# Unpadded buckets in a four-layer graph network on one core: the two last edge passes step over pairs of 512 sorted places and a bucket

## The chip, the core and the metric

The kernel runs on one core of one Trainium2 chip. The engines that matter here are TensorE (matmuls; PE in the rows, PEld for its weight loads), VectorE (DVE), ScalarE (ACT), GpSimd (POOL) and SyncE (SP). SP issues plain DMAs; POOL issues the indirect DMAs, which gather or scatter 128 rows each by a column of row numbers. The metric is the device time of one execution, in microseconds (us), lower is better.

## The reference, cut to what matters

There are N = 12500 nodes with 64 features and E = 200000 edges, sorted by `dst`. Four graph layers follow one another, each with a residual and a layer norm. The change touches the last two. They sum over edges in the other direction, into `src`, so that the order of the edges in memory is of no use to them:

```python
edge_index = jnp.stack([src, dst])
x = _layernorm(x + L0(x, src, dst, ...))            # sums into dst
x = _layernorm(x + L1(x, edge_attr_4, ...))         # sums, minima, maxima into dst
# layer 2: row = src, col = dst
alpha = edge_weight[:, None] * (concat([x[row], x[col]]) @ weight)
out   = segment_sum(alpha, row) / max(counts, 1) + bias
x = _layernorm(x + out)
# layer 3: edge_row = src, edge_col = dst
agg = segment_sum(x[dst] * edge_weight[:, None], src)
x = _layernorm(x + agg @ W + b)
```

## The kernel before, in words

Nodes lie in 98 tiles of 128 (`NT` = 98). The program runs phase after phase, with a barrier between them: `prepare`, `pass_gin` and `node_gin` (layer 0), `messages_pna`, `pass_pna`, `node_pna_out`, `node_pna_gru` (layer 1), `pass_scatter`, `pass_sum`, `node_sums` (layer 2), `pass_gather`, `node_sums` (layer 3).

A pass over edges goes in batches of four tiles of 128 edges, eight batches to a round (`rounds`: a hardware loop whose body is eight `tick`s). `STEPS` = 1664 tiles of 128 edges make `NB` = 416 batches and 52 rounds.

**Sorting by source.** The 98 tiles of source nodes are the buckets. `pass_gin` counts, beside its own work, how many edges of each bucket lie on each partition; `Starts.places` turns these counts into the first place of each bucket, rounded up so that every bucket begins at a multiple of 128 places. `pass_scatter` computes for each edge its place, and writes a sentence of 68 numbers (the weighted row of x[dst], weight, 1, row number of dst, number of src within its tile) into the table `scattered` in DRAM with indirect DMAs on POOL. Places that no edge takes must read as zeros; `pass_gin` writes them on SP's queue (17 DMAs, line 425), in the shadow of its own gathers. `Starts.store` leaves a list that says to which bucket each tile of 128 places belongs.

**pass_sum** reads the table back, two batches per DMA (line 1479). For a batch q, four 128x128 matrices of zeros and ones are made (does place p's source equal node n?): two on VectorE (line 1538), two on POOL (line 1492). TensorE multiplies each by its 128 sentences into a piece of PSUM of its own (line 1505, four matmuls, which are eight instructions in fp32), and VectorE adds the four pieces one after the other into `sums`, each at the tile that the list names (line 1545). The comparisons for batch q wait for the matmuls of batch q-2 (two buffers), the matmuls of q wait for both comparisons and for the sums of q-2, and VectorE does the sums of q-2 in the same tick as the comparisons of q. The addresses of the sums are numbers in registers: once in each round, VectorE loads 32 of them from SBUF (`round_tiles`, line 375; its first and its last, shorter load are lines 377 and 379). ScalarE keeps weight, row number and source of each place for the last pass (lines 1517 to 1519).

**pass_gather** walks the same 416 batches. VectorE copies four columns of row numbers into `slots` (line 1593), POOL gathers 4 x 128 rows of x by them (line 363, called from line 1567) into a ring of eight batches, VectorE makes four matrices (line 1598: equal source, times weight), TensorE multiplies (line 1578), and VectorE adds four pieces to `sums` (line 1609), with four tile numbers loaded into registers in every tick (line 1603).

Of the kernel before, what the change touches and what calls it, by code (L numbers as in the profile page):

```python
# [19 lines left out]
I32 = mybir.dt.int32  # L20
U8 = mybir.dt.uint8
# [4 lines left out]
P = 128  # L26
# [26 lines left out]
TABLE = STEPS + -(-(STEPS * P - E) // P)  # L53
# [6 lines left out]
FILLS = 17  # L60
ZERO = TABLE * SENT // (4 * FILLS)
assert ZERO * 4 * FILLS == TABLE * SENT

# [29 lines left out]
def rounds(eng, tick, behind, between=None):  # L93

    ahead = -(-behind // ROUND) if behind > ROUND else 1
    for b in range(ahead * ROUND):
        tick(b // ROUND * ROUND, b % ROUND)
    if between is not None:
        between()
    with eng.Fori(ahead, ROUNDS) as r:  # L100
        base = r * ROUND
        for b in range(ROUND):
            tick(base, b)
    for b in range(behind):
        tick(NB, b)


def live(base, b, lag):

    return not isinstance(base, int) or 0 <= base + b - lag < NB  # L110
# [38 lines left out]
def prepare(nc, s, A):  # L149
# [31 lines left out]
    with nc.Block() as block:  # L181
# [66 lines left out]
        def _(dve):  # L248
# [10 lines left out]
            v.memset(s.zeros, 0.0)  # L259
# [110 lines left out]
def round_tiles(eng, regs, list_row, base, b, lag, top, width):  # L370


    if b == 0:
        if not isinstance(base, int):
            eng.load(regs, list_row[0:1, bass.ds((base - lag) * B4, ROUND * B4)])
        elif base == 0:
            eng.load(regs[lag * B4:], list_row[0:1, 0:(ROUND - lag) * B4])
        else:
            eng.load(regs[0:lag * B4], list_row[0:1, (base - lag) * B4:base * B4])
    if live(base, b, lag):  # L380
        return [eng.snap(eng.snap(j, min_val=0, max_val=top) * width) for j in regs[b * B4:(b + 1) * B4]]


# [5 lines left out]
def pass_gin(nc, s, A):  # L389
# [13 lines left out]
    bucket_col, src_rel_col, dst_row_col = (ar.f32(STEPS) for _ in range(3))  # L403
# [3 lines left out]
    tiles_spread, column_work, columns_ready, saved, cleared, counted = (  # L407
        s.sem("gin_" + n) for n in ("tiles_spread", "column_work", "columns_ready", "saved", "cleared", "counted"))
# [4 lines left out]
    with nc.Block() as block:  # L413
# [6 lines left out]
        def _(sp):  # L420
            sp.dma_start(tile_i, s.tile_list.partition_broadcast(P)).then_inc(tiles_spread, 16)
            rows_of = s.scattered.rearrange("(p t) f -> p (t f)", p=P)
# [5 lines left out]
            for n, t in enumerate((s.weight_col, bucket_col, src_rel_col, dst_row_col)):  # L428
                sp.dma_start(s.saved_cols[:, n * STEPS:(n + 1) * STEPS], t).then_inc(saved, 16)
            sp.wait_ge(cleared, 16 * FILLS)  # L430
# [18 lines left out]
        def _(dve):  # L449
# [7 lines left out]
            def columns():  # L457

                v.tensor_scalar(low_i, s.feature_row, P - 1, None, ALU.bitwise_and)
                done(v.tensor_scalar(high_i, s.feature_row, 7, None, ALU.logical_shift_right))  # L460
                v.tensor_copy(src_rel_col, low_i)
                v.tensor_copy(high, high_i)
                done(v.tensor_scalar(inside, s.rel_col[:, :], 0.0, None, ALU.is_ge))
                v.scalar_tensor_tensor(out=s.message_row[:, :], in0=src_rel_col, scalar=float(NTP), in1=high,
# [8 lines left out]
                v.scalar_tensor_tensor(out=dst_row_col, in0=s.rel_col[:, :], scalar=float(NTP), in1=tile_f,  # L473
                                       op0=ALU.mult, op1=ALU.add).then_inc(columns_ready, 1)
# [33 lines left out]
class Starts:  # L508

    def __init__(self, s, wk, total, before):
# [3 lines left out]
        self.total_i, self.ones_row = wk.i32(NT), wk.f32(NT)  # L516
# [1290 lines left out]
```

## Time and profile before

| what | value |
|---|---|
| median of 3 runs | 10744.25 us (10734.9 to 10751.86) |
| the profiled execution: its own time | 10763.78 us |
| its span, first to last instruction | 10762.0 us |
| mean granted TensorE clock | 0.61 of full speed |
| PE / PEld / DVE / ACT / POOL busy | 55% / 47% / 54% / 14% / 65% of the span |
| DMA packets, bytes | 432423, 508.46 MB |

A row of the trace gives a start, a duration, the engine, the line of the kernel, the operation and, in brackets, how long the engine had been idle before it and what ended that. DVEq, SPq and the like are the sequencers of these engines, which handle registers and waits; a row of theirs is not busy time. "issue" names idle time in which the engine waited for nothing that the trace shows. Some stretches of the trace lack records.

### The profile page before, as it was taken

To read this page: it belongs to the slowest core of one execution; us is meant where nothing else is said; L and a number is where in the kernel's file an instruction comes from. 1 tells how busy PE (TensorE), PEld (TensorE's weight loads), DVE (VectorE), ACT (ScalarE), POOL (GpSimd) and SP (SyncE) were. 2 spreads that over 40 slices of the span, in tenths; PEclk is the share of its full clock that TensorE was granted. 3 is DMA by queue.
4 is the path that set the end of the run, shared out by engine and by line. 5 is a ranking of instruction groups with operands and counts; after the bars stand their busy time and mean duration, and the time that the engine had idled before them with its cause. 6 is when DMAs were issued, how large, how long until landed. Compare 5 with 4: busy or idle time off the path is not lost. (4 is left out here: it accounts for less than half of the span.)

```text
span 10762.0 us, 152824 instructions
## 1 busy us (share of the span) xinstructions
PE 5954.8 (55%) x28786; PEld 5101.5 (47%) x28787; DVE 5766.7 (54%) x19865; ACT 1470.5 (14%) x5251; POOL 6979.1 (65%) x7510
## 2 busy tenths in 40 slices
PE   2333333366999999986333333336666533333335
PEld 2333333345777777776333333336666433333334
DVE  5444444424777777777655555544444444444442
ACT  0000000012444444443000000000000000000001
POOL 4777777732777777741777777764444377777772
PEclk5555555556999999997555555555555555555555
DMA  4111121201222222211111111111111011111113
GB/s 133 53 58 60 57 62 52 65 14 42 53 53 53 53 53 53 53 43 31 53 53 53 53 53 53 53 48 50 50 50 50 23 27 27 27 27 27 27 27 21
DMA packets 432423, 508.46 MB, mean 47 GB/s; under 512 B 155819, under 2 KB 283612, under 8 KB 431736
## 3 DMA queue, kind: packets, MB, share of 16 engines
q0 software_dynamic: 214864, 230.46, 10.0%
q1 hardware_dynamic: 214293, 274.28, 8.8%
q10 hardware_dynamic: 3218, 3.20, 0.1%
q8 instruction: 17, 0.28, 0.0%
q14 instruction: 31, 0.25, 0.0%
HBM read 359.50 MB, written 147.90 MB: 47 GB/s over the span
## 5 line engine op out<-in xcount | busy, mean ns | idle before, releaser
L1359 POOL DMA_INDIRECT scattered<-work x1664 | 1626.2, 977 | 841.3 <-issue 505.7
L363 POOL DMA_INDIRECT work<-message_table,work x1664 | 1603.7, 964 | 823.8 <-issue 505.9
L363 POOL DMA_INDIRECT work<-in_x_dram,work x1664 | 1641.4, 986 | 553.8 <-issue 409.9
L363 POOL DMA_INDIRECT work<-x_saved,work x1664 | 1572.6, 945 | 656.8 <-issue 398.9
L443 PE MATMUL psum<-work 128*128 128x65 f32 x3328 | 813.6, 424 | 1347.6 <-DMA work<-in_x_dram,work 1294.6
L1578 PE MATMUL psum<-work 128*128 128x64 f32 x3328 | 817.5, 428 | 1330.7 <-DVE work L1598 706.2
L1388 PE MATMUL psum<-X,work 128*128 x3328 | 817.5, 425 | 1325.3 <-DVE work L1426 1275.6
L443 PEld LDWEIGHTS psum<-work 128*128 128x128 f32 x3328 | 740.3, 328 | 1421.0 <-issue 1293.7
L1578 PEld LDWEIGHTS psum<-work 128*128 128x128 f32 x3328 | 741.6, 328 | 1406.7 <-issue 1362.4
L1388 PEld LDWEIGHTS psum<-X,work 128*128 128x128 f32 x3328 | 741.5, 328 | 1401.4 <-issue 1401.4
L500 DVE TENSOR_TENSOR arena<-psum,arena 128x65 f32 x1664 | 375.3, 226 | 1225.1 <-PE psum L443 1034.2
L1505 PE MATMUL psum<-work 128*128 128x66 f32 x3328 | 766.4, 425 | 452.4 <-DVE arena L1545 381.5
L1609 DVE TENSOR_TENSOR arena<-psum,arena 128x64 f32 x1664 | 373.6, 225 | 1152.3 <-PE psum L1578 971.2
L1505 PEld LDWEIGHTS psum<-work 128*128 128x128 f32 x3328 | 726.5, 329 | 492.3 <-DVE arena L1545 428.6
L1492 POOL TENSOR_SCALAR work<-iota_row,work 128x128 f32<-128x128 f32 x832 | 521.3, 636 | 648.6 <-PE psum L1505 637.1
L990 DVE TENSOR_TENSOR arena<-psum,arena 128x256 f32 x1664 | 689.6, 414 | 230.6 <-issue 227.0
L903 PE MATMUL psum<-work 128*128 128x256 f32 x3328 | 793.8, 382 | 2.0 <-ACT work L946 2.0
L903 PEld LDWEIGHTS psum<-work 128*128 128x128 f32 x3328 | 601.9, 191 | 76.1 <-issue 7.5
L1408 DVE SCALAR_TENSOR_TENSOR work<-work,counter 128x99 f32<-128x99 bf16 x1664 | 529.8, 318 | 157.7 <-DVE arena L1441 53.3
L946 ACT ACTIVATE work<-psum,last_col 128x128 f32<-128x128 f32 x1664 | 474.4, 368 | 475.8 <-PE psum L911 475.7
L1426 DVE TENSOR_TENSOR work<-psum,work 128x260 f32<-128x260 f32 x416 | 178.1, 428 | 664.8 <-ACT work L1374 664.8
L1015 DVE TENSOR_TENSOR_SCAN work<-work,psum 128x512 f32<-128x512 bf16 x416 | 529.1, 1272 | 0.1
(256 smaller groups left out, 9201.1 us busy)
## 6 DMA issues: line engine op xcount, KB each, us to landing
scattered<-work SPq DMA_DIRECT2D x17, 3532.0 KB
work<-scattered SPq DMA_DIRECT2D x208, 272.0 KB, 2.7
work<-reset_rows SPq DMA_DIRECT2D x416, 128.0 KB, 2.9
work<-rel_rows SPq DMA_DIRECT2D x416, 128.0 KB, 3.1
work<-in_x_dram,work POOLq DMA_INDIRECT x1664, 2.4
work<-message_table,work POOLq DMA_INDIRECT x1664, 2.4
scattered<-work POOLq DMA_INDIRECT x1664, 2.2
work<-x_saved,work POOLq DMA_INDIRECT x1664, 2.4
```

What stands on the lines that cost most here:

```text
L363: pool.indirect_dma_start(ring_rows(b % RING, i), None, table, bass.IndirectOffsetOnAxis(ap=slots[:, b, i:i + 1], axis=0)).then_inc(landed ...
L443: m = nc.tensor.matmul(o[:, i * C1:(i + 1) * C1], onehot[:, b % 2, i, :], ring[:, b % RING, i, :], start=True, stop=True)
L903: m = nc.tensor.matmul(s.bank(PART + b % 2 * 2, 2)[:, i * W4:(i + 1) * W4], onehot[:, (b - 4) % 4, i, :], parts[:, (b - 4) % 4, i, C:5 * C ...
L946: m = nc.scalar.activation(parts[:, (b - 3) % 4, i, 3 * C:5 * C], s.bank(BACK)[:, i * P:(i + 1) * P], ACT.Copy, scale=s.last_col[:, bass.d ...
L990: v.tensor_tensor(to, s.bank(PART + b % 2 * 2, 2)[:, i * W4:(i + 1) * W4], to, ALU.add).then_inc(added, 1)
L1015: v.tensor_tensor_scan(running[:, r2 % 2, :], resets[:, r2 % 4, :], s.bank(TURN), running[:, (r2 + 1) % 2, B4 * P - 1:B4 * P], ALU.add, AL ...
L1359: pool.indirect_dma_start(s.scattered, bass.IndirectOffsetOnAxis(ap=at, axis=0), rows[:, b, i, :], None).then_inc(sent[b], 16)
L1388: m = nc.tensor.matmul(s.bank(X_BANK + b % 2)[:, i * C1:(i + 1) * C1], spread[:, b % 2, i, :], s.X[:, bass.ds(tiles[i], C1)], start=True, ...
L1408: v.scalar_tensor_tensor(out=found, in0=bucket_row, scalar=at, in1=counter, op0=ALU.is_equal, op1=ALU.mult, accum_out=place[:, b * B4 + i: ...
L1492: m = nc.gpsimd.tensor_scalar(onehot[:, b % 2, i], s.iota_row[:, :], ring[:, b // 2, b % 2 * B4 + i, TAG + 1:SENT], None, ALU.is_equal)
L1505: m = nc.tensor.matmul(s.bank(PART + b % 2)[:, i * F:(i + 1) * F], onehot[:, b % 2, i, :], ring[:, b // 2, b % 2 * B4 + i, 0:F], start=Tru ...
L1578: m = nc.tensor.matmul(s.bank(PART + b % 2)[:, i * C:(i + 1) * C], onehot[:, b % 2, i, :], ring[:, b % RING, i, 0:C], start=True, stop=True)
```

## The change

Buckets follow one another without gaps: the first place of a bucket is the number of edges in the buckets before it. So 200000 edges take `GROUPS_E` = 391 groups of 512 places (`BATCH`), and only the end of the last group is empty. A group may now hold the end of one bucket and the beginning of the next. A step is a pair of a group and a bucket that has places in it; in order, there are at most 391 + 98 - 1 = 488 of them (`PAIRS`), and always 488 are run. `Starts` writes three lists for them: `pair_tile` (four times the group of a step), `pair_bucket`, and `pair_last` (for a group, how many steps are done when it is done with).

The number of the source that a sentence carries is now that of the whole graph, so that a comparison adds 128 times the bucket to the row 0 to 127 before it compares (two operations in one instruction, two operands per partition). Edges outside a tile get a source that no node has, and row number 0. The clearing of the table is gone.

`pass_sum` has 488 steps with one DMA of 512 places each. In a step, three comparisons are on VectorE and one is on POOL, which is given its addend by ScalarE (`first`); the four matmuls accumulate into one piece of PSUM, and one sum follows. VectorE, ScalarE and SP each load one number into a register in each step.

`pass_gather` gathers 391 groups. The weighting moves from the matrices to the gathered rows, on ScalarE, which also copies the row numbers into `slots`; SP counts which groups are done with. TensorE and VectorE go through the 488 steps: one register load per step on TensorE, two on VectorE, four comparisons, four accumulating matmuls, one sum.

```diff
 def rounds(eng, tick, behind, between=None, total=NB):
...
 # pass_gin, SP
-            for k in range(FILLS):
-                sp.wait_ge(part_ready, (k + 1) * (NB // (FILLS + 2)))
-                sp.dma_start(rows_of[:, 4 * k * ZERO:4 * (k + 1) * ZERO].rearrange("p (n m) -> p n m", m=ZERO),
-                             s.zeros.unsqueeze(1).broadcast_to((P, 4, ZERO))).then_inc(cleared, 16)
...
 # pass_gin, VectorE, columns()
+                v.tensor_scalar(src_col, s.feature_row, OUTSIDE, None, ALU.add)
...
+                v.scalar_tensor_tensor(out=src_col, in0=inside, scalar=-float(OUTSIDE), in1=src_col,
+                                       op0=ALU.mult, op1=ALU.add)
...
+                v.tensor_tensor(dst_row_col, dst_row_col, inside, ALU.mult).then_inc(columns_ready, 1)
...
 # pass_scatter, VectorE
-                    v.tensor_copy(place_i, place[:, half]).then_inc(map_work, HALF)
-                    v.tensor_scalar(lane_i, place_i, P - 1, None, ALU.bitwise_and).then_inc(map_work, HALF)
-                    v.tensor_scalar(tile_i, place_i, 7, None, ALU.logical_shift_right).then_inc(map_work, HALF)
-                    v.scalar_tensor_tensor(out=place_col[:, bass.ds(base * B4 + half.start, HALF * B4)], in0=lane_i,
-                                           scalar=float(TABLE), in1=tile_i, op0=ALU.mult, op1=ALU.add).then_inc(map_work, HALF)
+                    v.tensor_copy(place_col[:, bass.ds(base * B4 + half.start, HALF * B4)], place[:, half]).then_inc(mapped, HALF)
...
 # pass_sum, SP
+                sp.load([at], s.pair_tile[0:1, bass.ds(q, 1)])
+                sp.reg_alu(group, at, 2, ALU.logical_shift_right)
...
+                sp.dma_start(ring[:, b].rearrange("p t f -> p (t f)"),
+                             places[:, bass.ds(of, 1), :].rearrange("p g n -> p (g n)")).then_inc(landed[b], 16)
 # POOL
-    HERE = 2
-                for i in range(HERE, B4):
-                    m = nc.gpsimd.tensor_scalar(onehot[:, b % 2, i], s.iota_row[:, :],
-                                                ring[:, b // 2, b % 2 * B4 + i, TAG + 1:SENT], None, ALU.is_equal)
+    HERE = 3
+                pool.wait_ge(first_ready, q + 1)
+                for i in range(HERE, B4):
+                    m = nc.gpsimd.tensor_scalar(onehot[:, b % 2, i], s.iota_row[:, :], first[:, b:b + 1],
+                                                ring[:, b, i, TAG + 1:SENT], ALU.add, ALU.is_equal)
 # TensorE
-                    m = nc.tensor.matmul(s.bank(PART + b % 2)[:, i * F:(i + 1) * F], onehot[:, b % 2, i, :],
-                                         ring[:, b // 2, b % 2 * B4 + i, 0:F], start=True, stop=True)
+                    m = nc.tensor.matmul(s.bank(PART + b % 2)[:, 0:F], onehot[:, b % 2, i, :], ring[:, b, i, 0:F],
+                                         start=i == 0, stop=i == B4 - 1)
 # ScalarE
+                act.load([at], s.pair_tile[0:1, bass.ds(q, 1)])
+                nc.scalar.copy(first[:, b:b + 1], s.pair_first[:, bass.ds(q, 1)]).then_inc(first_ready, 1)
...
 # pass_gather, POOL
+                pool.wait_ge(slots_ready, base + (b + 1))
+                wait(pool, freed, base + (b - RING + 1))
...
+            rounds(pool, tick, 0, total=GROUPS_E)
 # ScalarE
+                    nc.scalar.copy(slots[:, b, :], s.sorted_dst[:, steps4(base, b)]).then_inc(slots_ready, 1)
...
+                        m = nc.scalar.activation(ring[:, r, i, 0:C], ring[:, r, i, 0:C], ACT.Copy, scale=s.sorted_weight[:, at])
 # TensorE
+                pe.load([at], s.pair_tile[0:1, bass.ds(q, 1)])
...
+                pe.wait_ge(weighted, pe.snap(group, min_val=0, max_val=GROUPS_E - 1) + 1)
 # VectorE
+                    dve.load([tile], s.pair_tile[0:1, bass.ds(q, 1)])
...
+                        m = v.tensor_scalar(onehot[:, b % 2, i], s.iota_row[:, :], s.pair_first[:, bass.ds(q, 1)],
+                                            s.sorted_src[:, bass.ds(n + i, 1)], ALU.add, ALU.is_equal)
...
+                    dve.load([offset], s.pair_offset[0:1, bass.ds(base + (b - 2), 1)])
...
+                    v.tensor_tensor(to, s.bank(PART + b % 2)[:, 0:C], to, ALU.add).then_inc(added, 1)
```

VectorE in the loop of `pass_sum`: before, the first tick of a round. L375 loads the 32 tile numbers, L1538 are the comparisons, L1545 the sums; rows called ISA or REGISTER_ALU compute addresses and hold waits.

```order
L375 TENSOR_LOAD arena
L381 ISA
L1532 ISA
L1538 TENSOR_SCALAR work<-iota_row,work 128x128
L1543 REGISTER_ALU
L1545 ISA
L1545 TENSOR_TENSOR arena<-psum,arena 128x66
L1538 TENSOR_SCALAR work<-iota_row,work 128x128
L1543 REGISTER_ALU
L1545 ISA
L1545 TENSOR_TENSOR arena<-psum,arena 128x66
L1543 REGISTER_ALU
```

Now, one tick of the loop; every tick has these rows. L1535 loads one number, L1541 are the comparisons, L1547 is the sum.

```order
L1535 ISA
L1535 TENSOR_LOAD arena
L1536 ISA
L1541 ISA
L1541 TENSOR_SCALAR work<-iota_row,arena,work 128x128 x3
L1547 ISA
L1547 TENSOR_TENSOR arena<-psum,arena 128x66
```

The load stood once in eight ticks, and stands now in each of them, ahead of the comparisons; of four sums in a tick one is left, and the comparisons are three in a row.

POOL in `pass_gather`: before, the start of the loop and its first tick; L100 is the loop, L116 the waits, L363 the four indirect DMAs of a batch.

```order
L100 UNCONDITIONAL_BRANCH
L100 ISA
L116 ISA
L363 DMA work<-x_saved,work 128x65 x4
L116 REGISTER_ALU
```

Now, the same place; L102 is the loop, L118 and L1577 are the waits, L1581 the indirect DMAs of a group.

```order
L102 UNCONDITIONAL_BRANCH
L102 ISA
L118 REGISTER_ALU
L1581 DMA work<-x_saved,work 128x65 x4
L1577 REGISTER_ALU
```

A tick of POOL has the same DMAs and as many address rows as before; what moved is that its loop ends after 391 ticks, not 416, and what it waits for comes from ScalarE (slots) and SP (freed groups), not from VectorE.

## Rows read from the trace of the kernel before

**Rows 1.** Page part 2: busy tenths in 40 slices of the span; granted clock.

```profile
POOL 4777777732777777741777777764444377777772
PEclk5555555556999999997555555555555555555555
```

**Rows 2.** Three lines by source: min/median/max ns, then first and last start.

```profile
L1505 PE MATMUL psum<-work x3328: 420/422/481, 7200.9 to 8356.7; 128*128 128x66 f32 x196
L1359 POOL DMA_INDIRECT scattered<-work x1664: 965/969/1355, 5051.9 to 7184.0; - x185
L363 POOL DMA_INDIRECT work<-x_saved,work x1664: 940/944/1063, 8504.8 to 10583.3; - x185
```

**Rows 3.** Timeline of VectorE in pass_sum at the start of a round.

```profile
7624.43 0.28 DVE L1538 TENSOR_SCALAR work<-iota_row,work 128x128 f32<-128x128 f32 x1 [7.78 <-issue]
7624.76 0.23 DVE L1545 TENSOR_TENSOR arena<-psum,arena 128x66 f32 x1
...
7625.13 0.97 DVE L1545 TENSOR_TENSOR arena<-psum,arena 128x66 f32 x3
7626.16 0.29 DVE L1538 TENSOR_SCALAR work<-iota_row,work 128x128 f32<-128x128 f32 x1
```

**Rows 4.** Timeline of TensorE in pass_sum, one round: weight loads and matmuls.

```profile
7603.76 3.49 PEld L1505 LDWEIGHTS psum<-work 128*128 128x128 f32 x16 [7.67 <-DVE arena L1545]
7603.76 14.92 PE L1505 MATMUL psum<-work 128*128 128x66 f32 x64 [7.48 <-DVE arena L1545]
...
7607.49 3.49 PEld L1505 LDWEIGHTS psum<-work 128*128 128x128 f32 x16 [0.24 <-DVE arena L1545]
```

**Rows 5.** Register loads on VectorE, by source: 24, 32, 8 and 4 numbers.

```profile
L377 DVEq TENSOR_LOAD <-arena x1: 5350/5350/5350, 7193.7 to 7193.7; - x1
L375 DVEq TENSOR_LOAD <-arena x51: 7106/7109/7130, 7213.8 to 8333.0; - x51
L379 DVEq TENSOR_LOAD <-arena x1: 1832/1832/1832, 8355.0 to 8355.0; - x1
L1603 DVEq TENSOR_LOAD <-arena x416: 944/948/962, 8504.2 to 10604.4; - x139
```

**Rows 6.** POOL's comparisons in pass_sum by source; VectorE's in pass_gather, timeline.

```profile
L1492 POOL TENSOR_SCALAR work<-iota_row,work x832: 590/600/705, 7196.5 to 8354.3; 128x128 f32<-128x128 f32 x167
9504.76 1.12 DVE L1598 TENSOR_SCALAR work<-iota_row,arena 128x128 f32<-128x128 f32 x4
```

**Rows 7.** Timeline of the end of pass_gather.

```profile
10601.14 1.97 PE L1578 MATMUL psum<-work 128*128 128x64 f32 x8 [4.99 <-DMA work<-x_saved,work]
...
10607.54 1.78 PEld L1578 LDWEIGHTS psum<-work 128*128 128x128 f32 x8 [4.62 <-issue]
10607.55 1.97 PE L1578 MATMUL psum<-work 128*128 128x64 f32 x8 [4.43 <-DMA work<-x_saved,work]
10609.66 1.33 DVE L1609 TENSOR_TENSOR arena<-psum,arena 128x64 f32 x4 [5.07 <-PE psum L1578]
```

**Rows 8.** Timeline of the start of pass_gather.

```profile
8498.56 5.39 DVE L1586 MEMSET arena<- 128x6400 f32 x1 [5.96 <-issue]
8503.87 0.53 DVE L1593 COPY work<-arena 128x4 int32<-128x4 int32 x7
```

**Rows 9.** Windows: busy us (instructions) of PE, PEld, DVE, ACT, POOL; clock; DMA.

```profile
2530.00:2550.00 20.00, 20.00 (x80) 16.18 (x79) 4.72 (x14) 5.08 (x12) 0.00 (x0) 0.50 0.14 59
4780.00:4800.00 20.00, 20.00 (x154) 20.00 (x153) 17.09 (x48) 11.04 (x25) 0.00 (x0) 1.00 0.00 0
```

**Rows 10.** pass_gin: POOL's gathers in two windows, with and without clearing; timeline of `columns`.

```profile
1340.00:1440.00 100.00, 76.23 (x79) 0.50 0.21 61
2140.00:2240.00 100.00, 76.37 (x78) 0.50 0.12 26
...
155.43 1.03 DVE L463 TENSOR_SCALAR arena<-rel_col 128x1664 f32<-128x1664 f32 x1
...
156.49 1.89 DVE L464 SCALAR_TENSOR_TENSOR message_row<-arena 128x1664 int32<-128x1664 f32 x1
```

More of the change, by code:

```diff
@@ L90, in i32, with rounds @@
         return self.f32(n).bitcast(I32)
-def rounds(eng, tick, behind, between=None):
+def rounds(eng, tick, behind, between=None, total=NB):
     ahead = -(-behind // ROUND) if behind > ROUND else 1
+    whole = total // ROUND
     for b in range(ahead * ROUND):
@@ L99, in rounds @@
         between()
[L100 removed]
+    with eng.Fori(ahead, whole) as r:
         base = r * ROUND
@@ L103, in rounds, with live @@
             tick(base, b)
[L104 to L110, printed above, removed]
+    for b in range(total - whole * ROUND + behind):
+        tick((whole + b // ROUND) * ROUND, b % ROUND)
+def live(base, b, lag, total=NB):
+    return not isinstance(base, int) or 0 <= base + b - lag < total
 def wait(eng, sem, value):
@@ L547, in places @@
-        done(v.tensor_scalar(counter[:, NT:BUCKETS], self.before[:, NT:BUCKETS], float(STEPS * P), None, ALU.add))
-    def store(self, nc, sp):
-        sp.wait_ge(self.list_ready, 1)
-        with nc.allow_non_contiguous_dma(reason="one number for each 128 places"):
-            sp.dma_start(self.s.sorted_list.rearrange("(c p) -> p c", p=P), self.of_tile_i).then_inc(self.list_stored, 16)
-        sp.wait_ge(self.list_stored, 16)
+        done(v.tensor_copy(self.counts, self.total[:, 0:NT]))
+        done(v.tensor_tensor_scan(self.upto, self.ones_row, self.counts, 0.0, ALU.mult, ALU.add))
@@ new lines, in places @@
+        for c in range(n):
+            done(v.tensor_scalar(self.compare, self.step, self.s.tile_no[:, c:c + 1], 0.0, ALU.is_lt, ALU.add,
+                                     accum_out=self.bucket[:, c:c + 1]))
+        for c in range(n):
+            done(v.tensor_scalar(self.compare, self.group, self.s.tile_no[:, c:c + 1], 0.0, ALU.is_le, ALU.add,
+                                     accum_out=self.ended[:, c:c + 1]))
+        v.tensor_tensor(counter[:, 0:NT], self.counts, self.before[:, 0:NT], ALU.add)
@@ new lines, in places @@
+        done(v.tensor_tensor(self.first, numbers, self.bucket, ALU.subtract))
+        v.tensor_tensor(self.ended, numbers, self.ended, ALU.add)
+        v.tensor_scalar(self.lists_i[:, 0, :], self.first, float(B4), None, ALU.mult)
+        done(v.tensor_copy(self.lists_i[:, 1, :], self.bucket))
+        done(v.tensor_scalar(self.lists_i[:, 2, :], self.ended, 1.0, None, ALU.add))
+        v.engine_nop().then_inc(self.lists_ready, 1)
+    def store(self, nc, sp):
+        sp.wait_ge(self.lists_ready, 1)
+        with nc.allow_non_contiguous_dma(reason="one number for each step"):
+            for k in range(3):
+                sp.dma_start(self.s.pair_lists[k].rearrange("(c p) -> p c", p=P), self.lists_i[:, k, :]).then_inc(self.lists_stored, 16)
+        sp.wait_ge(self.lists_stored, 16 * 3)
@@ L1572, in tick @@
+            tile, offset = dve.alloc_register("last_tile"), dve.alloc_register("last_offset")
             def tick(base, b):
                 q = base + b
-                pe.wait_ge(onehot_ready, q + 1)
-                pe.wait_ge(landed[b % RING], landings(base, b))
-                wait(pe, added, B4 * q)
-                for i in range(B4):
-                    m = nc.tensor.matmul(s.bank(PART + b % 2)[:, i * C:(i + 1) * C], onehot[:, b % 2, i, :],
-                                         ring[:, b % RING, i, 0:C], start=True, stop=True)
@@ L1614, in node_sums @@
+            rounds(dve, tick, 2, total=PAIRS)
+            dve.wait_ge(added, PAIRS + 1)
 def node_sums(nc, s, A, layer, out=None):
```

347 lines of the change are left out of this document (178 added, 169 removed).

## The prediction

> **What bounds the kernel now.** The page first: in most slices POOL is busy seven tenths and TensorE's clock stands at half of full speed [rows 1]. Those are the four passes in which POOL issues indirect DMAs; a gap of about 0.3 us follows each DMA, so that seven tenths is all that POOL gives. A dip from 7 to 4 marks `pass_sum`. The chain of waits on the page reaches back only into the last norm and says nothing of these passes, so I read each by its lines and timeline.
>
> In `pass_gather` the first DMA starts at 8504.8 and the last at 10583.3: 2078.5 us for 1663 intervals, 1.250 us each, of which a DMA takes 0.944 [rows 2]. POOL sets the pace of this pass: four DMAs are 5.0 us, while TensorE needs 1.97 us for a batch [rows 7].
>
> In `pass_sum` matmuls run from 7200.9 to 8356.7 [rows 2], 1155.8 us or 2.78 us a batch. TensorE is the longest engine in a batch: 16 weight loads take 3.49 us from the first to the last, and the next 16 come 3.73 us after them (7607.49 less 7603.76), so a batch costs 1.87 us in the middle of a round [rows 4]. The rest is one wait per round: TensorE idle for 7.67 us [rows 4], because VectorE had idled 7.78 us before its first comparison [rows 3], of which 7.11 is the load of 32 numbers into registers [rows 5]. Eight batches at 1.87 and one such wait are 22.4 us, and 52 rounds of it are 1167, close to what is measured.
>
> **The change, part by part.**
>
> *Steps of `pass_sum`.* There are 488 now, not 416, and the stop of 7.7 us in each round goes. What paces a step then? Three candidates.
>
> TensorE: the eight matmul instructions stay. Sixteen weight loads in a row take 3.49 us [rows 4] and eight alone 1.78 [rows 7], so eight behind eight others cost 1.71. So 1.71 is the floor at this clock and 1.87 is what the batch cost with today's handshake.
>
> VectorE: the loads of 4, 8, 24 and 32 numbers took 0.948, 1.832, 5.350 and 7.109 us [rows 5]. That is 0.22 us for each number and 0.07 for the instruction, on one line through all four, so one number is 0.29 us. A single load is not in the trace; its bounds are 0.22 and the 0.95 of four, and I take 0.29, by the line. Around it come waits and addresses: without any load VectorE pauses 0.06 us between two batches (7625.13 + 0.97 to 7626.16, [rows 3]), and around the long load 7.78 - 7.11 = 0.67. I take 0.5 for pause and load together, between 0.35 and 0.96. Three comparisons with two operands per partition: four of the last pass take 1.12 us together [rows 6], so three take about 0.86. One sum is 0.23 [rows 3]. Together 0.5 + 0.86 + 0.2 = 1.56 us: less than TensorE's 1.71.
>
> The handshake: comparisons of step q+1 start 0.14 us after the matmuls of q-1 end (10607.55 + 1.97 to 10609.66, [rows 7]); then 0.86 + 0.23 and some 0.06 until TensorE may start q+1. Two steps therefore need 1.97 + 0.14 + 1.15 = 3.26 us, 1.63 a step. POOL's one comparison is 0.60 with one operation [rows 6]; with two it lies between that and double, 1.20. Doubled, the same loop is 1.97 + 0.2 + 1.2 + 0.1 = 3.47, 1.74 a step: no more than TensorE's own time.
>
> All three lie close under TensorE. I take 1.76 us a step, nearer to 1.71 than to 1.87, since the two-buffer loop now holds one sum and not four. 488 x 1.76 = 859; against 1156 that is **-297 us**. Start and end of the pass stay. The loads of the table, 488 of half the size, keep eight slots of lead, some 14 us, and SP and ScalarE have little else; their one-number loads are costed like VectorE's.
>
> *Gathers.* 1564 DMAs instead of 1664: 100 x 1.250 = **-125 us**, if the 488 steps behind them keep up. POOL allows 391 x 5.0 / 488 = 4.0 us a step. VectorE's tick is 1.56 + 0.26 (a fourth comparison) + 0.29 (a second load) = 2.1 us; TensorE's load falls beside matmuls already issued. So they keep up by a factor of nearly two, also where two steps share a group. ScalarE's part, four scalings and a copy for a group, is hidden under the same 5.0 us.
>
> *Ends of that pass.* The last gather starts at 10583.3, but the last sum only at 10609.7 [rows 7]: TensorE waits for data there, and its batches come 6.4 us apart. These are tiles without an edge, in which every row number is 0: 200000 edges are 1563 tiles, half a tile lost in each bucket makes that about 1612, and 52 of the 1664 are empty. The change leaves 192 empty places. I expect 8 us from last gather to last sum, for 27: **-20 us**. At the start, VectorE clears `sums` for 5.39 us before it copies the first row numbers [rows 8]; ScalarE does that now with nothing ahead of it: **-5 us**.
>
> *`pass_gin`.* The 17 clearing DMAs cost nothing today: POOL is busy 76.2 of 100 us beside them and 76.4 behind them [rows 10]. So leaving them out gains nothing. The three operations that join `columns` cost about 1.0, 1.9 and 1.9 us by their neighbours [rows 10], and the pass waits for VectorE there: **+4 us**.
>
> *`pass_scatter`.* It is POOL's: 2132 us for 1663 intervals, 1.28 us each [rows 2]. The DMAs stay 1664. The operations taken off VectorE were hidden under them: 0. The lists (three for one) and the shorter chain in `Starts` I set at 0, within 3.
>
> The sum is -297 - 125 - 20 - 5 + 4 = -443. From the profiled execution's 10763.8 that gives 10321; the median of the runs lies 19.5 lower, so about **10300 us**.
>
> *A rule against this.* The lines of the loads say 0.29 us for one number. The Trainium skill says otherwise: "DMA: Bandwidth & Descriptors", in its section on latency and other measured facts, gives a register load a floor of about 600 ns. By it VectorE's tick would be an estimated 1.87 us and the pass an estimated 55 us longer, 10355. No load of fewer than four numbers here can show which holds; the four lengths lie on a line without a bend.
>
> **The rivals.**
>
> *The handshake paces `pass_sum`.* VectorE, ScalarE, SP, POOL and TensorE pass each other a step with little slack, and each has a load or wait that it did not have. With 1.9 to 2.2 us a step, say 2.05, the pass takes 1000, and the time is 10300 + 142 = 10440. For it: TensorE waits for three others in each step, and all estimates lie within 0.2 us of its own; a single load at two or three times the 0.29 us ends here too. Against: two buffers and eight slots of lead.
>
> *The clock rises.* With the stops gone TensorE works without a break in `pass_sum`. At full clock a matmul step would be about half, and VectorE's 1.56 would pace: 761 us, 10200. For it: the phase at 4780 is busy without a break and has clock 1.00 [rows 9]. Against: at 2530 TensorE is as busy, and the clock is 0.50 [rows 9]; and the 64 matmuls of a round, 14.9 us on end, do not raise it either [rows 4]. The rule of "TensorE: Matmul & The Clock Gate", in the Trainium skill's section on the clock gate, is that activity releases the throttle; the window at 2530 shows that a busy row alone is not that.
>
> *The steps pace `pass_gather`.* If comparisons, matmuls and sum followed one another without overlap, a step would be 0.5 + 1.12 + 1.97 + 0.3 + 0.5 = 4.4 to 4.5 us; 488 of them are 2196, for 1954 + 8 otherwise: about 10535. Two buffers speak against it.
>
> *Slower: the load of one number costs as much as that of four.* Then VectorE's tick in `pass_sum` is 0.95 + 0.67 + 0.86 + 0.23 = 2.7 us, with the long load's pause around it; 488 x 2.7 = 1318, 162 more than before, which eats the 146 that `pass_gather` gives: 10760, and more with any further cost. It decides from 2.67 us a step on, where 488 steps take the 1156 us of before and those 146.
>
> **How the numbers follow.** A difference of 0.2% is about what a measurement of this kernel can tell from none. My forecast has 0.62, its own range 10265 (1.71 us a step) to 10390 (1.87 us a step, and the 1.28 us of the scatter's DMAs for the gathers). The handshake has 0.20, the clock 0.08, the paced gather 0.05, the dear load 0.05. Faster is the first four, 0.95, less what I may have overlooked: 0.94. The last, by its own middle, is no change or slower: 0.02 and 0.04. The range leaves out the clock, the last two and the far end of the handshake, together under 0.2: 10230 to 10480.
>
> **What would show each step.** In the changed kernel's `pass_sum`, one-number loads near 0.29 us; weight loads without gaps, 1.7 to 1.8 us a step; clock 0.50; first to last matmul near 860 us. In `pass_gather`, POOL's DMAs 1.25 us apart to the end, nearly none of its idle time ended by ScalarE or SP, about 1954 us from first to last, and the last sum 8 us behind the last gather. I am wrong if VectorE's pause between ticks is over 0.8 us, if POOL waits for freed groups, or if its two-operation comparison takes over 1.3 us.

## Result and the profile after

The changed kernel takes **10250.9 us** (median of 4 runs, 10248.1 to 10254.6) beside 10748.1 for the kernel before (4 runs, 10734.9 to 10757.6): a ratio of 0.9537, 95% interval 0.9521 to 0.9552. Between the two profiled executions (10763.8 and 10254.6) lie 509 us, and they are found in these stretches:

| stretch | before, us | after, us | difference | predicted |
|---|---|---|---|---|
| `pass_gin`, its first gather to its last | 2147.2 | 2101.0 | -46 | +4 |
| last gather of `pass_gin` to last of `pass_pna` | 2427.5 | 2427.6 | +0.1 | 0 |
| last gather of `pass_pna` to first DMA of `pass_scatter` | 335.3 | 341.0 | +6 | 0 |
| `pass_scatter`, first to last DMA | 2132.1 | 2137.6 | +5 | 0 |
| last DMA of `pass_scatter` to first matmul of `pass_sum` | 16.9 | 17.3 | +0.4 | 0 |
| `pass_sum`, first to last matmul | 1155.8 | 832.7 | -323 | -297 |
| last matmul to first gather | 148.1 | 138.8 | -9 | -5 |
| `pass_gather`, first to last gather | 2078.5 | 1960.4 | -118 | -125 |
| last gather to the end | 178.7 | 154.6 | -24 | -20 |

The page of the changed kernel, part 2, to be held against [rows 1]:

```profile
PE   2333333347999999998533333333999644444446
POOL 4777777750777777771377777777555377777773
PEclk7555555555999999998655555555555555555555
```

`pass_sum` is now the last three slices in which TensorE reads 9 (the 9s of the middle are `pass_pna`, at full clock); its granted clock there is 0.5 of full speed, as before. Its lines by source, with those of the scatter and the last pass ([rows 2]); min/median/max ns, then first and last start:

```profile
L1505 PE MATMUL psum<-work x3904: 420/421/450, 7166.3 to 7999.0; 128*128 128x66 f32 x196
L1362 POOL DMA_INDIRECT scattered<-work x1664: 965/969/1206, 5011.4 to 7149.0; - x185
L1581 POOL DMA_INDIRECT work<-x_saved,work x1564: 940/944/6982, 8137.8 to 10098.2; - x196
```

Two steps in the middle of `pass_sum`, timeline ([rows 3, 4]), and 50 us of TensorE's weight loads:

```profile
7501.20 0.86 DVE L1541 TENSOR_SCALAR work<-iota_row,arena,work 128x128 f32<-128x128 f32 x3 [0.71 <-PE psum L1505]
...
7501.34 0.96 POOL L1492 TENSOR_SCALAR work<-iota_row,work 128x128 f32<-128x128 f32 x1 [0.74 <-PE psum L1505]
...
7501.97 0.22 DVE L1547 TENSOR_TENSOR arena<-psum,arena 128x66 f32 x1
...
7502.91 0.86 DVE L1541 TENSOR_SCALAR work<-iota_row,arena,work 128x128 f32<-128x128 f32 x3 [0.71 <-PE psum L1505]
...
7479.83 50.47 PEld L1505 LDWEIGHTS psum<-work 128*128 128x128 f32 x236
```

A step is 7502.91 - 7501.20 = 1.71 us. VectorE and POOL each wait 0.7 us in it for TensorE, and TensorE for nobody: 236 loads stand in one row without a gap.

The loads of one number, on the queues of VectorE, ScalarE, SP and TensorE ([rows 5]), and POOL's comparison with two operations ([rows 6]):

```profile
L1535 DVEq TENSOR_LOAD <-arena x488: 299/305/334, 7162.2 to 7997.9; - x163
L1516 ACTq TENSOR_LOAD <-arena x488: 272/278/489, 7158.3 to 7986.9; - x163
L1473 SPq TENSOR_LOAD <-arena x488: 262/268/484, 7158.3 to 7984.7; - x163
L1616 PEldq TENSOR_LOAD <-arena x488: 296/301/335, 8136.8 to 10097.6; - x163
L1492 POOL TENSOR_SCALAR work<-iota_row,work x488: 831/965/4540, 7161.6 to 7996.3; 128x128 f32<-128x128 f32 x163
```

Start and end of `pass_gather`, timeline ([rows 7, 8]):

```profile
8136.76 0.77 ACT L1600 COPY work<-arena 128x4 int32<-128x4 int32 x7 [12.60 <-PEq L1760]
8137.79 6.98 POOL L1581 DMA_INDIRECT work<-x_saved,work  x1 [140.56 <-ACT work L1600]
8138.19 5.56 DVE L1633 MEMSET arena<- 128x6600 f32 x1 [6.06 <-issue]
...
10098.23 0.94 POOL L1581 DMA_INDIRECT work<-x_saved,work  x1 [0.30 <-issue]
...
10104.43 0.23 DVE L1651 TENSOR_TENSOR arena<-psum,arena 128x64 f32 x1 [4.98 <-PE psum L1625]
```

The last sum comes 6.2 us behind the last gather, for 26.4 before. At the start the first gather lasts 6.98 us instead of 0.94: VectorE's memset of `sums` starts 0.4 us behind it, and the gather ends 1.0 us after the memset does.

### The profile page after: what moved, and what is told of

Its sections match the earlier page's. It is cut to its first block and busy times, and to the rows that moved or that the text cites. A ratio compares the mean times of both kernels' runs of the same rounds, so it can differ in the third digit from the quotient of the medians.

```text
span 10252.8 us, 166535 instructions
## 1 busy us (share of the span) xinstructions
PE 6149.4 (60%) x29938; PEld 5333.4 (52%) x29939; DVE 5447.6 (53%) x17705; ACT 2113.5 (21%) x8535; POOL 6797.1 (66%) x7066
## 5 line engine op out<-in xcount | busy, mean ns | idle before, releaser
L364 POOL DMA_INDIRECT work<-in_x_dram,work x1664 | 1595.1, 959 | 553.8 <-issue 399.3
L1581 POOL DMA_INDIRECT work<-x_saved,work x1564 | 1485.0, 950 | 616.9 <-issue 396.5
L1625 PE MATMUL psum<-work 128*128 x3904 | 935.9, 426 | 1067.5 <-ACT work L1606 1054.5
L1625 PEld LDWEIGHTS psum<-work 128*128 128x128 f32 x3904 | 862.7, 329 | 1140.8 <-issue 1140.8
L424 PEld LDWEIGHTS psum<-work 128*128 128x128 f32 x3328 | 741.0, 328 | 1374.0 <-issue 1350.3
L1643 DVE TENSOR_SCALAR work<-iota_row,arena 128x128 f32<-128x128 f32 x1952 | 551.8, 366 | 1296.9 <-PE psum L1625 1296.9
L1505 PE MATMUL psum<-work 128*128 128x66 f32 x3904 | 833.1, 421 | 62.9 <-POOL work L1492 62.9
L1505 PEld LDWEIGHTS psum<-work 128*128 128x128 f32 x3904 | 832.9, 333 | 63.0 <-DVE work L1541 63.0
L1606 ACT ACTIVATE work<-work,arena 128x64 f32<-128x64 f32 x1564 | 415.9, 337 | 1516.5 <-DMA work<-x_saved,work 1516.5
L1492 POOL TENSOR_SCALAR work<-iota_row,work 128x128 f32<-128x128 f32 x488 | 466.9, 957 | 380.3 <-PE psum L1505 368.7
L905 PEld LDWEIGHTS psum<-work 128*128 128x128 f32 x3328 | 600.0, 190 | 76.5 <-issue 7.5
L1541 DVE TENSOR_SCALAR work<-iota_row,arena,work 128x128 f32<-128x128 f32 x1464 | 422.9, 346 | 347.3 <-PE psum L1505 347.3
```

Source lines behind the costliest of these rows:

```text
L364: pool.indirect_dma_start(ring_rows(b % RING, i), None, table, bass.IndirectOffsetOnAxis(ap=slots[:, b, i:i + 1], axis=0)).then_inc(landed ...
L424: m = nc.tensor.matmul(o[:, i * C1:(i + 1) * C1], onehot[:, b % 2, i, :], ring[:, b % RING, i, :], start=True, stop=True)
L905: m = nc.tensor.matmul(s.bank(PART + b % 2 * 2, 2)[:, i * W4:(i + 1) * W4], onehot[:, (b - 4) % 4, i, :], parts[:, (b - 4) % 4, i, C:5 * C ...
L1492: m = nc.gpsimd.tensor_scalar(onehot[:, b % 2, i], s.iota_row[:, :], first[:, b:b + 1], ring[:, b, i, TAG + 1:SENT], ALU.add, ALU.is_equal)
L1505: m = nc.tensor.matmul(s.bank(PART + b % 2)[:, 0:F], onehot[:, b % 2, i, :], ring[:, b, i, 0:F], start=i == 0, stop=i == B4 - 1)
L1581: pool.indirect_dma_start(ring[:, b, i, :], None, table, bass.IndirectOffsetOnAxis(ap=slots[:, b, i:i + 1], axis=0)).then_inc(landed[b], 16)
```

## The experiments

All but three are edits of the changed kernel. Passes are told by first and last start of their lines, as in the table.

**All four comparisons on VectorE.** POOL's block and ScalarE's copy for it are left out.

```diff
-    HERE = 3
+    HERE = 4
-                pe.wait_ge(pool_ready, q + 1)
```

> The changed kernel with all four comparisons of a step of pass_sum on VectorE; POOL's block and ScalarE's copy for it are gone. Theory (TensorE's eight weight loads are the floor, 1.707 us a step): VectorE's four comparisons are 1.12 us, and two steps of the two-buffer loop take 1.97 + 0.14 + 1.12 + 0.06 = 3.3 us, 1.65 a step, still under the floor; the first to the last matmul stay at 833 us, and the time at 10251 within 0.1%. Rival (VectorE's tick paces as soon as a comparison is added): 1.12 + 0.22 + 0.30 for the load + 0.35 for waits and addresses is 2.0 us a step, 976 us, 143 us longer.

```profile
L1491 PE MATMUL psum<-work x3904: 421/421/478, 7148.4 to 8007.6; 128*128 128x66 f32 x196
```

`pass_sum` takes 859.2 us, 1.760 a step: 26.5 us more, and the time is 10267.2 (ratio 0.9557, 0.9541 to 0.9573). Neither theory: two steps take 2 x 1.76 = 3.52 us, not 3.3. In this trace the weight loads of a step never begin sooner than 0.25 us after its last comparison ends, and the next comparisons begin 0.15 us after the matmuls; the theory had 0.06 and 0.14 for these two. With the measured ones its sum gives 3.49. So the floor holds only just; one comparison more on VectorE and the handshake paces.

**Two comparisons on POOL, as before the change.**

```diff
-    HERE = 3
+    HERE = 2
```

> The changed kernel with two comparisons of a step on VectorE and two on POOL, as before the change. Theory (POOL's two-operation comparison is 0.957 us and lies in the two-buffer loop): two steps take 1.97 + 0.2 + 1.91 + 0.1 = 4.2 us, 2.1 a step; first to last matmul 1025 us, 192 longer. Rival (TensorE's floor hides POOL's second comparison as it hides the first): 833 us, no change.

```profile
L1505 PE MATMUL psum<-work x3904: 421/421/452, 7151.4 to 8143.0; 128*128 128x66 f32 x196
...
L1492 POOL TENSOR_SCALAR work<-iota_row,work x976: 781/788/4523, 7145.9 to 8140.6; 128x128 f32<-128x128 f32 x196
```

991.6 us, 2.03 a step, 10397 in all. The theory's mechanism; its size (1025) was 33 us too large, because only one of the two comparisons takes 0.957: of the 976, the half that begin while a comparison of VectorE runs take 0.96 us (median), the other half 0.785. The split three and one is worth 159 us of `pass_sum`.

**Eight numbers in each load.**

```diff
-                    dve.load([at], s.pair_offset[0:1, bass.ds(base + (b - 2), 1)])
+                    dve.load(ats, s.pair_offset[0:1, bass.ds(base + (b - 2), 8)])
```

> The changed kernel, but VectorE loads eight numbers in each step of pass_sum and uses one. Theory (a load costs its own duration on VectorE's sequencer, 1.83 us for eight, and today 0.75 us of a step are a wait for TensorE): 1.53 us more, of which 0.75 are absorbed, so 2.49 us a step, first to last matmul 1215 us, 382 longer. Rival (a load stops the whole tick, with a pause of 0.67 us around it as in the kernel before): 1.83 + 0.67 + 0.86 + 0.22 = 3.6 us a step, 1750 us, some 920 longer. Second rival (loads run beside the comparisons and sums and are hidden): no change.

```profile
L1505 PE MATMUL psum<-work x3904: 420/421/452, 7154.2 to 8278.7; 128*128 128x66 f32 x196
...
L1535 DVEq TENSOR_LOAD <-arena x488: 598/1841/1864, 7150.1 to 8278.7; - x163
```

1124.5 us, 2.30 a step, +292, where the theory had 382 and the rivals 920 and nothing. The theory's mechanism: a load costs its own time once VectorE's slack is used up. Its size was 90 us too large: of the 1.54 us more, 0.94 were absorbed and not the 0.75 seen as a wait.

**The kernel before with short loads**: four tiles in each tick instead of 32 in each round.

```diff
-                tiles = round_tiles(dve, js, s.sorted_tile, base, b, 2, NT, F)
+                    four = js[b * B4:(b + 1) * B4]
+                    dve.load(four, s.sorted_tile[0:1, steps4(base, b, 2)])
```

> The kernel before, but in pass_sum VectorE loads the four tiles of a batch in each tick, where it loaded 32 at the start of a round. Theory (the stop of 7.7 us a round is the load of 32 numbers, which no queue covers, while a short one is taken up beside comparisons and sums that wait in VectorE's queue): the stop goes and nothing comes in its place, 416 batches at 1.87 us, first to last matmul 778 us instead of 1156, 378 less. Rival (loads cost the same in whatever portions, 0.95 us a batch in line with the rest): 2.78 to 2.82 us a batch, 1156 to 1173 us, no gain.

```profile
L1505 PE MATMUL psum<-work x3328: 421/421/481, 7180.6 to 8341.1; 128*128 128x66 f32 x196
  DVE arena L1549: 755.7, 821
...
L1532 DVEq TENSOR_LOAD <-arena x416: 944/949/970, 7175.0 to 8341.9; - x139
```

1160.5 us where it had been 1155.8: the rival (1156 to 1173). (The second row is TensorE's idle time, in us and times, and what ended it: VectorE's sums.) The stop of a round was a price for each number, paid in one piece, and doing away with the stop alone brings nothing. The reason stands in VectorE's timeline of the kernel before, in the middle of a round: two batches back to back.

```profile
7628.27 0.28 DVE L1538 TENSOR_SCALAR work<-iota_row,work 128x128 f32<-128x128 f32 x1 [0.53 <-PE psum L1505]
...
7629.97 0.29 DVE L1538 TENSOR_SCALAR work<-iota_row,work 128x128 f32<-128x128 f32 x1
```

Its comparisons and four sums take 1.70 us a batch; with 0.95 for four numbers that is 2.65 of the 2.79 that a batch takes with short loads, so VectorE paces there. With the long load it is 8 x 1.70 + 7.11 = 20.7 us of the 22.2 of a round. In a step of the changed kernel the same engine has 0.31 for one number, 0.86 for three comparisons and 0.22 for one sum, 1.4 us, and TensorE's 1.71 paces. No run takes the fewer numbers and the fewer sums apart.

**Every row number 0 in `pass_gather`.** The right rows are left out of the sums.

```diff
-                    nc.scalar.copy(slots[:, b, :], s.sorted_dst[:, steps4(base, b)]).then_inc(slots_ready, 1)
+                    nc.scalar.activation(slots[:, b, :], s.sorted_dst[:, steps4(base, b)], ACT.Copy, scale=0.0)...
```

> The changed kernel, but all row numbers of pass_gather are 0, so that every gathered row is row 0 of the table (the right rows are left out). Theory (the late batches at the end of the kernel before were late because all 512 rows of a batch are one row): batches come 6.4 us apart, 391 of them take about 2500 us instead of 1960, and POOL waits for freed groups. Rival (they were late for another reason, the last batches of any pass are): first to last gather stay at 1960 us.

First to last gather take 2642.3 us (8124.9 to 10767.2), 6.76 a batch; POOL stands between batches, and waits there for ScalarE's row numbers, not for freed groups as expected:

```profile
9501.18 0.94 POOL L1581 DMA_INDIRECT work<-x_saved,work  x1 [0.30 <-issue]
9504.40 0.94 POOL L1581 DMA_INDIRECT work<-x_saved,work  x1 [2.28 <-ACT work L1600]
```

ScalarE, which also weights the rows, is held up by their landing. Time from issue to landing, here, in the changed kernel, and for the gathers of the kernel before from 10500 us on:

```profile
DMA to landing us min/median/max: 7.4/41.2/43.0
DMA to landing us min/median/max: 2.3/2.5/3.4
DMA to landing us min/median/max: 2.4/10.7/24.0
```

The theory holds: gathers that all read one row land late, and so did the last ones of the kernel before (none took over 3.7 us up to 10400), where by the program the places without an edge stand. The unpadded buckets leave 192 such places and not some 52 tiles of them.

**`pass_gin`: the clearing, put back and held back.** First the 17 DMAs in the changed kernel, then in the kernel before with `sp.wait_ge(part_ready, NB)` ahead of each and behind the writing of the columns, then the kernel before as it is.

```diff
+                sp.wait_ge(part_ready, (k + 1) * (NB // (FILLS + 2)))
+                sp.dma_start(rows_of[:, 4 * k * ZERO:4 * (k + 1) * ZERO]..., s.zeros...).then_inc(cleared, 16)
```

> The changed kernel with the 17 clearing DMAs of the kernel before put back into pass_gin, at the same places on SP (they clear a table that pass_scatter then fills whole). First to last gather of pass_gin took 2210.7 us before, and 2152.6 to 2164.6 in the five kernels with the changed pass_gin. Theory (the clearing cost the 46 to 58 us): back to 2200 to 2211 us, with some 200 gathers over 960 ns again. Rival (the other `columns` work or the phase of VectorE's comparison against POOL's gathers made the difference): it stays at 2150 to 2165 us, with 25 to 60 slow gathers.

> The kernel before, with its 17 clearing DMAs held back until the last batch of pass_gin has been multiplied; they then run after the pass's gathers, and the end of the pass gets longer by them. Theory (clearing beside the gathers costs): first to last gather of pass_gin falls from 2210.7 to 2150 to 2165 us. Rival (the change in `columns` or in phase made it): it stays near 2210 us.

> The kernel before, unchanged, profiled a second time. If the length of its pass_gin is its own, the gathers behind `columns` take 2147 us again, within 5, with over 200 over 960 ns; if it is a matter of the execution, as far down as the 2113 us that it took with the clearing held back.

From the pass's first gather to its last: 2119.3 us with the clearing put back, 2112.8 with it held back, and only **2105.7** for the unchanged kernel before in a second profile, where the first had shown 2147.2. (The expectations' 2210 counts 63 us more, with the DMAs ahead of it; by that count the first two are 2183 and 2176, between theory and rival in both.) The short-load kernel, whose `pass_gin` is that of before, took 2115.0. The changed `pass_gin` took 2101.0, 2091.2, 2088.1, 2090.6 and 2089.8 in five kernels. So against the second execution of the kernel before, 5 of the 46 us are left; the other 42 lie between two executions of one kernel, which may have been on two chips. Window 300 to 2200 of POOL (busy us, gathers, clock, DMA share, GB/s), first profile of before:

```profile
300.00:2200.00 1900.00, 1450.65 (x1475) 0.50 0.19 58
```

Second profile of before:

```profile
300.00:2200.00 1900.00, 1441.25 (x1506) 0.50 0.23 58
```

The changed kernel:

```profile
300.00:2200.00 1900.00, 1439.26 (x1512) 0.50 0.14 26
```

1900 us hold 1475, 1506 and 1512 gathers. What varies is how many gathers are slow: the gaps between them sum to 507 us in every one of these kernels. Behind the first 20 gathers, 216 took over 0.96 us in the first profile of before, 79 in the second, 46 in the changed kernel and 114 with the clearing put back; together they lost 64, 22, 15 and 34 us. All but at most one in each trace began while VectorE's comparison ran. One of them in the kernel with the clearing put back:

```profile
536.97 0.69 DVE L480 TENSOR_TENSOR work<-iota_row,rel_col 128x512 f32<-128x512 f32 x1
537.03 1.45 POOL L367 DMA_INDIRECT work<-in_x_dram,work  x1 [0.30 <-DVE work L476]
```

A gather that had begun before the comparison is not held, as here in the changed kernel:

```profile
533.28 0.94 POOL L364 DMA_INDIRECT work<-in_x_dram,work  x1 [0.30 <-DVE arena L486]
533.41 0.69 DVE L470 TENSOR_TENSOR work<-iota_row,rel_col 128x512 f32<-128x512 f32 x1
```

**The clearing with another comparison**: four operations with two operands per partition, which read one tensor.

```diff
-                    v.tensor_tensor(onehot[:, b % 2], s.iota_row[:, :]..., s.rel_col[:, steps4(base, b, lag)]..., ALU.is_equal)
+                    for i in range(B4):
+                        m = v.tensor_scalar(onehot[:, b % 2, i], s.iota_row[:, :],
+                                            s.rel_col[:, bass.ds((base + (b - lag)) * B4 + i, 1)], s.Xv[:, 0, C:C1],
+                                            ALU.is_equal, ALU.mult)
```

> The changed kernel with the 17 clearing DMAs put back and, beside that, pass_gin's comparison as four operations with two operands per partition. Theory (clearing costs nothing by itself: it delays the data, which moves VectorE's comparison to where it holds up a gather): with a comparison that doesn't hold POOL up, the gathers behind `columns` take 2086 to 2091 us as without clearing, and hardly any is over 960 ns. Rival (the clearing transfers themselves slow the gathers): 2115 to 2125 us, as with clearing and the old comparison (2119).

2089.4 us (143.0 to 2232.4), 10243 in all: the theory's time, on another chip than the 2119.3; on its own chip the kernel before took 2105.7 and, with short loads, 2115.0. The same place, then a gather that was held here too, and the window:

```profile
536.79 0.94 POOL L367 DMA_INDIRECT work<-in_x_dram,work  x1 [0.30 <-issue]
536.89 1.11 DVE L481 TENSOR_SCALAR work<-iota_row,rel_col,X 128x128 f32<-128x128 f32 x4
...
562.16 1.11 DVE L481 TENSOR_SCALAR work<-iota_row,rel_col,X 128x128 f32<-128x128 f32 x4
563.03 1.06 POOL L367 DMA_INDIRECT work<-in_x_dram,work  x1 [0.30 <-issue]
```

```profile
300.00:2200.00 1900.00, 1437.34 (x1519) 0.50 0.22 57
```

The transfers go on beside the gathers (57 GB/s) and cost next to nothing themselves: 2089.4 us with them, 2086.2 without them in the last run below. The new comparison holds gathers up as well, but for less: behind the first 20, 54 took over 0.96 us where the theory had hardly any, 52 of them begun while it ran; the longest took 1.07 us (1.47 with the old form), and all of them lost 4 us. In both forms a gather that begins with 0.15 to 0.20 us of the running instruction left loses about 0.05 us, and one with 0.20 to 0.25 left about 0.10; with 0.60 to 0.65 left, which only the long instruction has, it loses 0.50. So what these runs show is that a shorter instruction holds a gather less long. Whether it also matters that the old form reads two tensors is not shown: the old form cut into four was not run. Where the comparison falls against POOL's gathers differs with the kernel and the execution.

**Less of that work on VectorE.** First with `pass_pna`'s product and the memset of `pass_gather` too, then also `pass_scatter`'s comparison with a second operand.

```diff
-                    v.tensor_tensor(parts[:, r % 4, :, C:2 * C], u_sum, s.ew_col[...]..., ALU.mult).then_inc(u_ready, 1)
+                    for i in range(B4):
+                        m = v.tensor_scalar(parts[:, r % 4, i, C:2 * C], u_sum[:, i, :], s.ew_col[:, at], s.Xv[:, 0, C:C1],
+                                            ALU.mult, ALU.mult)
...
-            v.memset(sums, 0.0).then_inc(added, 1)
+                        nc.scalar.activation(sums..., s.iota_row[:, 0:F]..., ACT.Copy, scale=0.0).then_inc(added, 1)
```

> The changed kernel with three edits off VectorE's two-input operations: pass_gin's comparison as four operations with two operands per partition, pass_pna's product with the edge weight in the same form, and the zeroing of `sums` in pass_gather on ScalarE. Theory (an operation of VectorE that reads two tensors of SBUF, or fills a large one, holds up a POOL that is writing a gather; one with operands per partition doesn't): pass_gin loses its 23 to 59 gathers over 960 ns, 10 to 15 us; pass_pna its 410 gathers of over 1000 ns, 29 us; pass_gather's first gather takes 0.95 us and not 6.98, 6 us: together 45 to 50 us, about 10200. Rival (VectorE's tick grows by 0.4 us a batch and paces, or the slow gathers only move): same or slower, 10250 to 10350.

> The kernel before this one in the list (three edits), and pass_scatter's comparison against the lanes with a second operand per partition. Theory (as there): in pass_scatter the gathers that overlap this comparison lose about 20 us together, 10180. Rival (the comparison gets slower with the second operand and VectorE, which has the counting chain in that pass, paces): pass_scatter longer than 2136 us.

10476.5 (ratio 0.9736, 0.9719 to 0.9752) and 10479.0. `pass_pna` takes 2312.3 us where it had 2110.2. The product, in the first of the two:

```profile
L1010 DVE TENSOR_SCALAR work<-work,ew_col,X x1664: 300/308/547, 2551.9 to 4896.0; 128x64 f32<-128x64 f32 x185
```

It was one operation of 0.416 us. Four in a row take 0.97, and that pass's chain through VectorE had only a little room: the rival, but with 202 us more in that pass, well above the time it gave (10350 at most). `pass_scatter` got 8 us longer with the second edit (2143.2 beside 2135.5, and 2132 to 2139 in the kernels without it): that theory fell too.

Without these two edits:

> The changed kernel with pass_gin's comparison as four operations with two operands per partition and the zeroing of `sums` in pass_gather on ScalarE, without the product of pass_pna that cost time. Theory: pass_gin's gathers behind `columns` take 2086 us (2088 to 2101 in the changed kernel), those of pass_gather 1955 (1960): 7 to 20 us less in all, 10230 to 10245. Rival: the four operations take VectorE longer and nothing is gained, 10250.

```profile
8123.87 5.70 ACT L1604 ACTIVATE arena<-iota_row 128x6600 f32<-128x6600 f32 x1
...
8124.52 1.08 POOL L1583 DMA_INDIRECT work<-x_saved,work  x1 [140.56 <-ACT work L1602]
```

**10229.0 us** (10226.7 to 10235.5), ratio 0.9519 (0.9506 to 0.9532): the fastest of all, 22 us under the changed kernel's median. The two were not run side by side: their intervals against before overlap, their times do not. `pass_gin` 2086.2 us, `pass_gather` 1954.2, whose first gather now takes 1.08 us.

## Why the prediction came out right

The time (10250.9 for 10300) lies in the stated range, 10230 to 10480, but 14 us below the likeliest case's own, whose lower end was 10265; 1.71 us a step alone would have put that end at 10276. The two large terms held. Of the 66 us by which the profiled execution is shorter than the 10321 forecast for it, `pass_sum` gives 26 and `pass_gin` 50; the others add 10 the other way.

*Steps of `pass_sum`, -297.* Measured -323. The floor of 1.71 was exact (832.7 / 488 = 1.707), the load of one number lay on the line (0.30 for 0.29), POOL's comparison between its bounds (0.965). I had added 0.05 us a step for the handshake, which it needs only with four comparisons on VectorE (1.760). The handshake was nearer to pacing than my sum said: the sum had 0.06 us from the comparison to TensorE, and the run with four comparisons shows 0.25. The story of the term was wrong in one point, though: "the stop of 7.7 us in each round goes" was told as the saving, and the short-load run shows that going alone is worth nothing. What paced the pass before was VectorE's whole tick, loads and four sums together. That run's 2.79 us a batch lies near the 2.7 of the dear load, in part by luck: that price was for three comparisons and one sum.

The rule that I weighed against it, in the Trainium skill's "DMA: Bandwidth & Descriptors" (Latency and other measured facts), gives a floor of about 600 ns. The rows above say 0.27 to 0.31 on four queues: here the measurement decides, and the 488 loads of that line on VectorE alone are all below that floor.

*Gathers, -125.* Measured -118. The pace was 1.25 us to the end. The first gather's 6 us were not foreseen: the memset that I had freed from the head of VectorE's queue now ran beside it. With zeroing on ScalarE the pass takes 1954.2, the 1954 forecast. In the row of waits SP ends POOL's idle time 262 times, for 79.8 us, 0.30 each: the same gap as elsewhere, so no cost.

*Ends of that pass, -20 and -5.* Measured -24 and -9; 6.2 us instead of 8 from the last gather to the last sum. The cause of the first, equal row numbers, is shown by the run with row 0 and by the late landings. Of the -9, the 5 for the clearing are argued from the timelines; the other 4 stay open.

*`pass_gin`, +4.* **This is the term that was mis-sized**: -46 in the two profiles. Its step "The 17 clearing DMAs cost nothing today" rested on two windows of one execution [rows 10]. A second profile of before takes back 42 us. Over three executions with that `pass_gin` (2147.2, 2105.7, 2115.0) and five with the new one the means are 2122.6 and 2092.1, some 30 us apart, with a spread of 42 among the first. The time is lost through the comparison: nearly every slow gather began while it ran. How much of the 30 us is the clearing's doing, and how much the place at which the comparison happens to fall, stays open: put back into the changed kernel the clearing goes with 2119.3 us, but held back in the kernel before it still leaves 2112.8. The three operations in `columns` cost less than the +4: over the first 20 gathers, which run beside them, 8.8 us are lost to slow gathers in the changed kernel and 7.0 in the kernel before.

That the comparison holds up POOL fits the Trainium skill's "SBUF — State Buffer" (Who interferes with whom): a VectorE instruction with two SBUF inputs contends with a GpSimd instruction that reads SBUF. A gather that began beside it took up to 1.47 us for 0.94. That sentence does not cover the form with one tensor, beside which a gather took up to 1.07.

*`pass_scatter`, 0 within 3.* Measured +5, and +6 ahead of it for the lists. Neither is shown to be the change's: three other executions of the kernel before and its edits took 2135.7, 2138.3 and 2139.0 us, and the next four of the changed kernel and its edits 2134.7 to 2136.0; ahead of the pass the former took 334 to 340 us and the latter 334 to 341.

*Rivals.* The handshake paced only when a comparison was moved or a load made longer; the granted clock stayed at 0.50 in `pass_sum` though TensorE had no break in 833 us; the steps did not pace `pass_gather` (POOL's gap there is 0.30).

## What to carry to other kernels

Before crediting a change with removing a stall, ask whether the work in the stall is owed anyway: loads cut into portions cost the same, and only fewer of them help. Profile the kernel before twice before explaining a few tens of microseconds by one pair of traces. And where POOL issues gathers, look at what VectorE is in the middle of when they begin: here the same work in four shorter instructions took VectorE longer and was still cheaper in `pass_gin`, but cost 202 us in `pass_pna`, where VectorE's own chain had no room.

## Unexpected in the hardware

A memset of 128x6600 on VectorE (5.56 us) stretched a gather that POOL had started 0.4 us before it to 6.98 us, and POOL's first comparison in `pass_sum` to 4.54; the same zeroing on ScalarE (5.70 us) left the gather at 1.08. Gathers of 512 equal row numbers come at 6.76 us a batch instead of 5.0.

POOL's comparison has two prices. Begun while a comparison of VectorE runs, it takes up to 0.97 us with two operations (0.965 the median in the changed kernel) and up to 0.705 with one; otherwise 0.79 and 0.60, as here in the run with eight numbers, where VectorE is idle:

```profile
7500.62 0.79 POOL L1492 TENSOR_SCALAR work<-iota_row,work 128x128 f32<-128x128 f32 x1 [0.92 <-PE psum L1505]
...
7502.43 0.91 DVE L1541 TENSOR_SCALAR work<-iota_row,arena,work 128x128 f32<-128x128 f32 x3 [2.03 <-issue]
```
